# The prologue of an adjacency-attention kernel: matmul operands, loads, folds and the first normalisation rearranged

**Profiler page.** How to read it: one execution, slowest core, us unless ns; L and a number is a source line. 1 busy time by engine, 2 the same in 40 slices (tenths; PEclk the granted TensorE clock), 3 DMA queues, 4 the chain that set the end, 5 groups by cost and what they waited for, 6 DMA issues and landing times.

```text
span 2160.6 us, 29185 instructions
## 1 busy us (share of the span) xinstructions
PE 2149.6 (99%) x9452; PEld 1765.3 (82%) x9452; DVE 1552.8 (72%) x3353; ACT 774.9 (36%) x1399; POOL 623.5 (29%) x410
## 2 busy tenths in 40 slices
PE   8999999999999999999999999999999999999999
PEld 4888888888888888888888888888888888888887
DVE  6767787676877768677686776768767687776855
ACT  3233342433424234252333424334242342523321
POOL 3141421404224042330424214142240422404222
PEclk9999999999999999999999999999999999999999
DMA  5424133332333332323332333313233223233211
GB/s 132 88 79 98 39 112 63 97 78 58 98 74 81 78 78 78 78 78 90 85 84 52 95 80 84 91 42 114 58 97 78 58 98 78 78 78 78 78 40 59
DMA packets 215369, 172.02 MB, mean 80 GB/s; under 512 B 8432, under 2 KB 205040, under 8 KB 207216
## 3 DMA queue, kind: packets, MB, share of 16 engines
q1 hardware_dynamic: 210384, 168.33, 31.0%
q10 hardware_dynamic: 4896, 2.89, 0.6%
HBM read 137.63 MB, written 33.55 MB: 79 GB/s over the span
## 4 chain that ended last, share of the span: by engine, by line
PE 99%; DVE 0%; ACT 0%; DMA 0%; issue 0%; SPq 0%; DVEq 0%
PE work L717 21%; PE work L719 21%; PE work L718 21%; PE o_ps L717 11%; PE o_ps L719 11%; PE o_ps L718 11%; PE o_ps L832 1%; DMA adj_in<-in_L_gnn_Wq_w_dram 0%; PE work L723 0%; PE work L756 0%; PE work L870 0%; DVE res L613 0%; PE o_ps L807 0%; DVE prob L555 0%; PE work L839 0%; ACT mT_hi L461 0%
## 5 line engine op out<-in xcount | busy, mean ns | idle before, releaser
L641 DVE TENSOR_TENSOR prob<-e_sb,prob 128x512 f32<-128x512 f32 x256 | 219.6, 858 | 366.9 <-ACT e_sb L412 363.2
L717 PE MATMUL o_ps<-v_hi,pT_hi 128*128 128x512 f32 x1024 | 404.5, 395 | 0.0
L718 PE MATMUL o_ps<-v_lo,pT_hi 128*128 128x512 f32 x1024 | 398.9, 390 | 0.0
L719 PE MATMUL o_ps<-v_hi,pT_lo 128*128 128x512 f32 x1024 | 398.9, 390 | 0.0
L717 PE MATMUL work<-hT_hi,uT_hi 128*128 128x512 f32 x1024 | 398.3, 389 | 0.0
L718 PE MATMUL work<-hT_lo,uT_hi 128*128 128x512 f32 x1024 | 398.3, 389 | 0.0
L719 PE MATMUL work<-hT_hi,uT_lo 128*128 128x512 f32 x1024 | 398.3, 389 | 0.0
L325 POOL TENSOR_TENSOR prob_sum<-prob 128x512 f32<-128x512 f32 x32 | 41.4, 1293 | 1041.5 <-DVE prob L641 1041.5
L412 ACT ACTIVATE e_sb<-work,s_col 128x512 f32<-128x512 f32 x256 | 175.5, 686 | 456.0 <-PE work L719 456.0
L325 POOL TENSOR_TENSOR prob_sum<-prob_sum,prob 128x512 f32<-128x512 f32 x192 | 262.8, 1369 | 242.6 <-DVE prob L641 242.6
L586 DVE STREAM_TRANSPOSE prob<-adj_in 128x512 f32<-128x512 f32 x256 | 280.6, 1096 | 0.0
(11 more groups left out here) (85 smaller groups left out, 3008.5 us busy)
## 6 DMA issues: line engine op xcount, KB each, us to landing
adj_in<-in_adj_dram SPq DMA_DIRECT2D x256, 256.0 KB, 4.6
res<-in_x_dram SPq DMA_DIRECT2D x32, 1024.0 KB, 4.8
out_dram<-res SPq DMA_DIRECT2D x31, 1024.0 KB, 3.9
xn<-in_x_dram SPq DMA_DIRECT2D x122, 256.0 KB, 5.5
xn<-in_x_dram ACTq DMA_DIRECT2D x6, 256.0 KB, 11.8
adj_in<-in_L_gnn_Wk_w_dram SPq DMA_DIRECT2D x4, 256.0 KB, 7.7
adj_in<-in_L_gnn_Wq_w_dram SPq DMA_DIRECT2D x4, 256.0 KB, 8.1
res<-in_L_gnn_Wv_w_dram ACTq DMA_DIRECT2D x1, 1024.0 KB, 10.9
```

Source lines behind the costliest of these rows:

```text
L641: dve.tensor_tensor(prob[:, u % RING], e_sb[:, u % 2], prob[:, u % RING], ALU.mult).then_inc(prob_ready, 1)
L717: pe.matmul(out_ps, lhs_hi, rhs_hi, start=first, stop=False)
L718: pe.matmul(out_ps, lhs_hi, rhs_lo, start=False, stop=False)
L719: return pe.matmul(out_ps, lhs_lo, rhs_hi, start=False, stop=last)
```

**Old kernel.**

| what | before |
| --- | --- |
| measured time, median of 3 | 2163.28 us (2163.16 to 2163.29) |
| profiled execution: its time, its span | 2162.43 us, 2160.6 us |
| TensorE busy | 2149.6 us, 99% of the span |
| VectorE, ScalarE, GpSimd busy | 1552.8, 774.9, 623.5 us |
| chain that ended last | TensorE 99% |
| ScalarE normalising blocks in the loop (L392), 128x128 | 480 in 196.4 us |
| ScalarE copies of small bias results (L454 to L456) | from 42.68 us to 44.04 us |
| TensorE product of both weights with strided operands (L832) | 32 records, 30.8 us in all |
| TensorE idle inside the prologue's loads | 6.12 us at the start |

**Task.**

```python
h = maximum(layernorm(x), 0)                 # no affine part, eps 1e-5
query = h @ Wq.T + bq
key   = h @ Wk.T + bk
value = h @ Wv.T + bv
w = adj * exp(query @ key.T)                 # (16, 1024, 1024)
w = w / sum(w, axis=2)
out = x + w @ value
```

**Patch.** Only the prologue is touched; the loop's instructions stay, except that the unused result of the key terms goes to a tile of its own. The weight product takes its moving operand as it lies in memory, contiguous, and the feature permutation is made up for when ScalarE reads the product out of PSUM. The loads are shared out and ordered anew over the two queues, the folds and the bias products stand at other places in TensorE's order. In graph 0 VectorE normalises 10 and 6 blocks of the two halves and ScalarE 6 and 10 (before: VectorE 16 and 10, GpSimd 6), and the readouts of the weight product come behind the last hidden group of graph 0. In the transposes of graph 0 the ring has two places in place of four, and the third and fourth transposes of Wv use other banks. Cut to its core:

```diff
-    BY_VECTOR = 10
+    FIRST_BY_VECTOR = (10, 6)
+    FIRST_BY_SCALAR = tuple(BPH - n for n in FIRST_BY_VECTOR)
...
+        def load_wqk(queue, c):
+            rows = slice(c * P, (c + 1) * P)
+            queue.dma_start(wk_in[:, c], wk[rows, :]).then_inc(wqk_loaded[c], 16)
+            queue.dma_start(wq_in[:, c], wq[rows, :]).then_inc(wqk_loaded[c], 16)
...
-            for c in range(CH):
-                rows = slice(c * P, (c + 1) * P)
-                sp.dma_start(wk_in[:, c], wk[rows, :]).then_inc(wqk_loaded[c], 16)
-                sp.dma_start(wq_in[:, c], wq[rows, :]).then_inc(wqk_loaded[c], 16)
-                if c == 0:
-                    for g in range(2, QUADS):
-                        load_first_x(sp, 0, g)
+            load_wqk(sp, 0)
+            for g in range(2, QUADS):
+                load_first_x(sp, 0, g)
+            for g in range(QUADS):
+                load_first_x(sp, 1, g)
+            sp.dma_start(wv_in[:, :, :], wv.rearrange("(c p) d -> p c d", p=P)).then_inc(wv_loaded, 16)
+            load_wqk(sp, 3)
+            sp.dma_start(bv_rep[:, :], bv.rearrange("(a d) -> a d", a=1).partition_broadcast(P)
+                          ).then_inc(bv_loaded, 16)
...
-            reciprocal_std(0, 0)
-            reciprocal_std(0, 1)
+            for half in range(HALVES):
+                reciprocal_std(0, half)
+                pool.wait_ge(rstd_ready, half + 1)
+                shifts(norm_blocks(half))
...
-            pool.wait_ge(xn_ready, BPH)
-            for n in range(BPH + BY_VECTOR, BLOCKS):
-                pool.tensor_scalar(xn[:, n], xn[:, n], minus_mean[:, n:n + 1], rstd[:, n:n + 1],
-                                   ALU.add, ALU.mult).then_inc(xn_ready, 1)
...
+            def first_normalised(half):
+                act.wait_ge(shift_ready, half + 1)
+                normalised_relu(first_blocks_by(FIRST_BY_SCALAR, half, FIRST_BY_VECTOR[half]), first_xn_by_scalar)
+            def key_bias_rows(c):
+                act.wait_ge(wqk_loaded[c], 32)
+                act.activation(bk_rows[c], wq_in[:, c], ACT.Copy, scale=bk_col[:, c:c + 1]
+                               ).then_inc(bk_rows_ready, 1)
+            def weight_hi(e):
+                act.wait_ge(wvT_done, e + 1)
+                act.activation(wvT_hi[:, e], work[:, WV_BANK[e]], ACT.Copy).then_inc(wvT_hi_ready, 1)
...
             for g in range(2):
                 load_first_x(act, 0, g)
+            load_wqk(act, 1)
             act.dma_start(bq_col[:, :], bq.rearrange("(c p) -> p c", p=P), allow_slow_non_contiguous=True
                           ).then_inc(biases_loaded, 16)
             act.dma_start(bk_col[:, :], bk.rearrange("(c p) -> p c", p=P), allow_slow_non_contiguous=True
                           ).then_inc(biases_loaded, 16)
-            for g in range(QUADS):
-                load_first_x(act, 1, g)
-            act.dma_start(wv_in[:, :, :], wv.rearrange("(c p) d -> p c d", p=P)).then_inc(wv_loaded, 16)
-            act.dma_start(bv_rep[:, :], bv.rearrange("(a d) -> a d", a=1).partition_broadcast(P)
-                          ).then_inc(bv_loaded, 16)
+            load_wqk(act, 2)
             act.wait_ge(biases_loaded, 32)
-            for e in range(CH):
-                if e == CH - 1:
-                    for c in range(CH):
-                        act.wait_ge(wqk_loaded[c], 32)
-                        act.activation(bk_rows[c], wq_in[:, c], ACT.Copy, scale=bk_col[:, c:c + 1]
-                                       ).then_inc(bk_rows_ready, 1)
-                act.wait_ge(wvT_done, e + 1)
-                act.activation(wvT_hi[:, e], work[:, WV_BANK[e]], ACT.Copy).then_inc(wvT_hi_ready, 1)
-            for g in range(CH):
-                hidden_hi(0, g)
+            for c in range(2):
+                key_bias_rows(c)
+            first_normalised(0)
+            weight_hi(0)
+            weight_hi(1)
+            hidden_hi(0, 0)
+            key_bias_rows(2)
+            hidden_hi(0, 1)
+            hidden_hi(0, 2)
+            key_bias_rows(3)
+            hidden_hi(0, 3)
+            weight_hi(2)
+            weight_hi(3)
+            first_normalised(1)
             act.wait_ge(wb_done, 1)
             for g in range(QUADS):
                 rows = slice(g * SQ, (g + 1) * SQ)
                 act.activation(c_block[rows, :], work[rows, C_BANK, g * P:(g + 1) * P], ACT.Copy)
             act.activation(a_col[:, :], work[:, A_BANK, 0:CH], ACT.Copy)
             act.activation(bqk[:, :], work[:, A_BANK, CH:CH + 1], ACT.Copy).then_inc(wb_ready, 1)
+            for g in range(CH, GROUPS):
+                hidden_hi(0, g)
             act.wait_ge(mT_done, 1)
             for e in range(CH):
-                act.activation(mT_full[e], o_ps[:, e], ACT.Copy)
-                act.activation(mT_hi[:, e], o_ps[:, e], ACT.Copy).then_inc(mT_hi_ready, 1)
-            for g in range(CH, GROUPS):
-                hidden_hi(0, g)
+                features = o_ps[:, e].rearrange("q (p e) -> q e p", e=CH)
+                act.activation(mT_full[e].rearrange("q (e p) -> q e p", e=CH), features, ACT.Copy)
+                act.activation(mT_hi[:, e].rearrange("q (e p) -> q e p", e=CH), features, ACT.Copy
+                               ).then_inc(mT_hi_ready, 1)
...
             row_stats(range(BPH))
             mean_sums(0, 0)
-            deviations(0, sum_bank, 0)
             dve.wait_ge(consts_ready, 1)
             dve.wait_ge(biases_loaded, 32)
             for c in range(CH):
                 last = dve.tensor_scalar(bq_rep[:, c], ones[:, :], bq_col[:, c:c + 1], None, ALU.mult)
             last.then_inc(bq_rep_ready, 1)
+            deviations(0, sum_bank, 0)
             variance(0, sum_bank, 0)
             dve.wait_ge(x_loaded[1], 16 * QUADS)
             row_stats(range(BPH, BLOCKS))
             mean_sums(0, 1)
+            dve.wait_ge(rstd_ready, 1)
+            mine = first_blocks_by(FIRST_BY_VECTOR, 0, 0)
+            normalise(mine[:5])
             deviations(0, sum_bank, 1)
+            normalise(mine[5:])
             variance(0, sum_bank, 1)
-            dve.wait_ge(rstd_ready, 1)
-            normalise(range(QUADS))
-            for e in range(3):
-                wvT_low(e)
-            normalise(range(QUADS, BPH))
+            wvT_low(0)
+            wvT_low(1)
+            hidden_half(0, 0)
+            wvT_low(2)
             wvT_low(3)
-            hidden_half(0, 0)
             dve.wait_ge(rstd_ready, 2)
-            normalise(range(BPH, BPH + BY_VECTOR))
+            normalise(first_blocks_by(FIRST_BY_VECTOR, 1, 0))
             hidden_half(0, 1)
-            dve.wait_ge(mT_lo_ready, CH)
...
-                    last = pe.matmul(o_ps[:, e], by_feature(wk_in, c)[:, e], by_feature(wq_in, c),
+                    last = pe.matmul(o_ps[:, e], by_feature(wk_in, c)[:, e], wq_in[:, c],
...
+            def key_bias_row(c):
+                pe.matmul(work[:, C_BANK], bq_rep[:, c], wk_in[:, c], start=(c == 0), stop=(c == CH - 1))
...
             sum_bank = work[:, SUM_BANK_0]
             weight_product(0)
+            weight_product(1, range(3))
             pe.wait_ge(consts_ready, 9)
             fold_means(0, sum_bank, 0)
-            weight_product(1, range(2))
+            weight_product(1, range(3, CH))
             fold_variances(0, sum_bank, 0)
-            weight_product(1, range(2, CH))
+            pe.wait_ge(bq_rep_ready, 1)
+            key_bias_row(0)
+            key_bias_row(1)
             weight_product(2, range(2))
             pe.wait_ge(var_ready, 1)
             fold_means(0, sum_bank, 1)
+            weight_product(2, range(2, CH))
+            key_bias_row(2)
+            fold_variances(0, sum_bank, 1)
             pe.wait_ge(wv_loaded, 16)
+            pe.wait_ge(var_ready, HALVES)
             for e in range(3):
                 transpose_wv(e)
-            fold_variances(0, sum_bank, 1)
-            weight_product(2, range(2, CH))
+            pe.wait_ge(wqk_loaded[CH - 1], 32)
+            key_bias_row(3)
+            weight_product(3, range(2))
             pe.wait_ge(wvT_lo_ready, 1)
             transpose_wv(3)
-            pe.wait_ge(bq_rep_ready, 1)
-            pe.wait_ge(wqk_loaded[CH - 1], 32)
             pe.wait_ge(wvT_lo_ready, 2)
-            for c in range(CH):
-                pe.matmul(work[:, C_BANK], bq_rep[:, c], wk_in[:, c], start=(c == 0), stop=(c == CH - 1))
-            weight_product(3, range(3))
-            pe.wait_ge(wvT_lo_ready, 3)
             pe.wait_ge(wq_bk_ready, CH - 1)
             for e in range(CH):
                 pe.matmul(work[:, A_BANK, e:e + 1], wq_bk.rearrange("o (p e) -> o e p", e=CH)[:, e], ones[:, 0:1],
                 last = pe.matmul(work[:, A_BANK, CH:CH + 1], bq_rep[:, c], bk_col[:, c:c + 1],
                                  start=(c == 0), stop=(c == CH - 1))
             last.then_inc(wb_done, 1)
-            weight_product(3, range(3, CH))
+            weight_product(3, range(2, CH))
```

(53 more changed lines are left out.)

**After the run.** About level: a run takes 0.16% less time than it did.

| | before | after |
| --- | --- | --- |
| measured time, median of 13 runs each | 2163.16 us (2162.08 to 2163.84) | 2158.84 us (2157.92 to 2162.56) |
| profiled execution: time, span | 2162.43, 2160.6 us | 2158.84, 2157.1 us |
| TensorE busy | 2149.6 us | 2138.5 us |
| fourth V tile of graph 0 starts | 54.96 us | 51.47 us |
| from there to the end of the span | 2105.64 us | 2105.63 us |

The ratio is 0.9984, with a 95% interval of 0.9976 to 0.9992. The last two rows are read from the timelines and the spans: the whole gain of the profiled execution, 2160.6 - 2157.1 = 3.5 us, is there when the fourth V tile starts (54.96 - 51.47 = 3.49 us). TensorE's busy time fell by 11 us, three times as much. By the medians the gain is 4.3 us; the two differ because the profiled execution of the kernel before was 0.7 us under its median, and that of the changed kernel stood at its median.

What follows compares the result with a forecast made beforehand. TensorE was taken as the bound, with only the fourth V tile's start counting: 45 + 3.9 + 1.5 = 50.4 us against 54.96, a gain of 4.6, called 5 us. Forecast 2158.3 us, 8 times in 10 between 2155.3 and 2161.0.

Steps and rivals of the forecast that it cites:

- The greater chance, 0.60: Whole kernel: faster by over 0.2% had chance 0.60, within 0.2% 0.36, slower by over 0.2% 0.04.
- only the start of the fourth V tile of graph 0 counts: Prologue: TensorE runs without a gap from this tile, at 54.96 us before; the time falls only by what it comes earlier.
- most of the saved TensorE work would be idle: Weight product: 32 records shorten by 0.5 us, 16 us of TensorE work go, not all gained since other engines set the start.
- The chain of VectorE and ScalarE: Prologue: last hidden group ends near 45 us, mT readouts 3.9 and first V tile 1.5 follow, fourth tile at 50.4 us.
- The second half of x was to land 2 us earlier: Start of the chain: this load lands some 2 us earlier; VectorE's statistics, ten blocks and two folds end at about 25 us.
- The half microsecond that was added for an overlap of the readouts: Fourth V tile: a little more gain where ScalarE's readouts overlap, raising the computed 4.6 us to 5 us.
- TensorE's own arrival at the fourth tile: Prologue: first V tile at about 40.3 us in place of 44.33, TensorE itself reaching the fourth near 49 us.
- the case in which nothing is gained: Prologue: loads or two-place ring delay VectorE and ScalarE, low TensorE clock costs the rest; 2163.5 us; within 0.2% had chance 0.36.

**Why the prediction was right, and where its terms were off.**

The kernel became 0.16% faster (ratio 0.9984, 0.9976 to 0.9992; medians 2163.16 and 2158.84 us), within the forecast range of 2155.3 to 2161.0 us and 0.5 us above the forecast 2158.3. The greater chance, 0.60, had been given to a gain of over 0.2%; by the ratio the gain is a little smaller than that. How near the time came is in part luck: a gain of 5 us was forecast, the medians give 4.3 and the two traces 3.5.

- **That only the start of the fourth V tile of graph 0 counts** was right: it moved from 54.96 to 51.47 us, and from there to the end it is 2105.6 us in both kernels.
- **That most of the saved TensorE work would be idle** was right. The weight product fell from 30.8 to 18.7 us of TensorE's time, 12 us; the forecast was 16. It took every record as 0.45 us, while records at full clock took 0.47, the last four ran at a granted clock of 0.50 (0.94 us each, as long as strided ones), and the first fourteen took 0.56 us each. TensorE now waits 8.3 us for VectorE and GpSimd inside the prologue; before it waited for neither ahead of the V tiles.
- **The chain of VectorE and ScalarE** (second half of x, statistics and folds, hidden groups, readouts of the weight product, first V tile) was right in its order, and late by about 1 us from its first term on. The second half of x was to land 2 us earlier and landed 0.4 us earlier (18.81 against 19.22 us); this is the term that was mis-sized. The first hidden transposes came at 28.61 us (forecast 27.5), the last hidden group ended at 46.2 (45), and the readouts of mT took 3.8 us (3.9). With the rest behind them as forecast, the gain at the fourth tile was 3.49 us for a forecast of 4.6. The half microsecond that was added for an overlap of the readouts did not come: they run after the last hidden group, with VectorE idle for 3.70 us.
- **TensorE's own arrival at the fourth tile**, put at 49 us, was 51.0 us. Its V tiles started at 41.67 and not 40.3 us. The forecast let ScalarE's bias copies set that start, but they ended at 41.1 us, while TensorE's last four weight records, at a granted clock of 0.50 from 36 us on behind an idle of 4.58 us, lasted until 42.7 us. A low clock had been named only as part of the case in which nothing is gained. That TensorE's arrival matters was seen with the four readouts of mT moved into ScalarE's gaps: the first V tile's low part was ready 1.7 us sooner, TensorE's wait was gone, and the fourth tile still started at 51.61 us (median 2159.18 us).

**The main cause of the gain** is the 3.49 us by which VectorE and ScalarE finish graph 0's first input sooner, and neither the contiguous operand nor the new order brings it alone. With the strided operand put back into the changed kernel the time was 2164.74 us, 1.7 us slower than before, because the folds queued behind the longer products and started 3.6 and 3.9 us late. With the contiguous operand alone in the kernel before it was 2163.27 us, no gain. The reason for the second, which the prediction did not see, is contention: the earlier readouts let GpSimd's subtractions begin beside VectorE's normalisation, whose ten blocks took 5.57 us and not 2.65. With one added wait that holds GpSimd back they took 2.65 us again and the time fell to 2161.18 us, so that 1.9 of the 4.3 us are to be had without the new order. The new order steers clear of this contention, since the readouts come last; the forecast gave it no price either way, and that it did no harm there is luck. The Trainium skill, page "SBUF — State Buffer", section "SBUF: two separate sides", states that VectorE and GpSimd share one pair of ports as an exclusive lock, for which VectorE contends in a 2-port performance mode or with two SBUF inputs, and which the instruction that starts first holds to its end. For the long additions and subtractions the trace agrees, with one block per GpSimd instruction of 1.3 us in place of one per 0.27 us; beside GpSimd's power of 128x16, which lasted 3.04 us, it does not show such a hold, as four blocks took 1.11 us in all. Which mode VectorE ran in is not seen in the trace. The changed kernel runs VectorE's blocks while GpSimd does no long additions, and ScalarE takes 16 of the 32 blocks: VectorE spent 9.85 us on its 26 blocks before (1.11, 6.09 and 2.65) and 4.33 us on its 16 after (1.36, 1.36 and 1.61). With VectorE given 26 blocks again in the new order, and GpSimd still silent, the time was 2161.24 us, so that the sharing with ScalarE is worth 2.4 us of the gain (2.3 us at the fourth V tile).

**Why not more**, with 12 us of TensorE's work gone: the last hidden group is ready 7.3 us sooner than before (46.2 against 53.5 us), the readouts of mT that now stand behind it take 3.8 us of that, and TensorE's own tiles would have allowed only 0.45 us more. With the same readouts moved into gaps, VectorE was ready 1.7 us sooner and the fourth tile no sooner, so both limits have to move together.

**Why some executions gained next to nothing** (up to 2162.56 us) is not settled. Two things are seen, and in the one trace of such an execution they go together. The first is the landing of the second half of x, the longest link of the chain in the changed kernel: in that trace, of the changed kernel with filler products in TensorE's idle, it came at 22.76 us in place of 18.81, and the fourth tile started 5.5 us later. The second is the clock. In the same execution it fell to 0.56 behind TensorE's longer wait, so that 4 us became 5.5, and of the changed kernel's 13 executions the six of 2159.54 us and more had a mean granted clock of 0.997, the seven of 2158.84 us and less one of 0.998. A late landing would give both, but the landing in those executions was not seen. A low clock alone is not the whole of it: with the filler products, executions with a mean clock of 0.999 took from 2157.90 to 2162.28 us. With the strided operand back, where TensorE's folds are later than x, the times lay within 1.25 us, which fits the landing. With the third part of Wk and Wq loaded behind x they lay within 1.7 us in place of 4.6; but a kernel timed beside that one with the loads left as they were spread by only 2.4 us, so this shows little.

**What to carry to other kernels.**

When one engine's work is cut by many microseconds in a stretch that several engines share, read off the first instant behind which nothing waits any more, and add up the chain that leads to it; the gain is what that instant moves. Before moving an elementwise pass, look at what GpSimd does in the same microseconds: work that starts sooner on one engine can double the time of another. A chain that no longer queues behind a busy engine hangs on its loads, and may take over their scatter: one trace here, with the load 4 us late, lost 5.5 us. TensorE, where it now waits, can also lose clock, which eats a part of the work that was saved.

**What the runs showed of the hardware.**

- One VectorE float32 `tensor_scalar` of 128x128 took 0.26 to 0.28 us alone and 1.3 us beside GpSimd `tensor_tensor` work of 128x512, one block for each GpSimd instruction. A DMA share of 1.07 beside it did nothing (0.265 us a block), nor did GpSimd's power of 128x16 (0.28 us a block).
- A float32 product of 128x512 took 0.95 us per record with a moving operand of stride four elements (7.57 us for eight, before), and 0.47 us with a contiguous one (1.88 us for four, after), both at a granted clock of 1.00. At 0.50 they took 0.99 (3.94 us for four, with the strided operand back) and 0.94 us: the strided one hardly depended on the clock, and there the contiguous one gained next to nothing. Up to about 9 us contiguous records came 0.85 us apart though the profile shows a granted clock of 1.00; why is open. The Trainium skill, page "SBUF — State Buffer", section "Door 1: The DMA port swizzle", says that each access that crosses to a new 16-byte line pays a penalty, and with this stride every access does; the trace shows such a cost at full clock, a doubling, and no run here tried another stride.
- Reading PSUM with the same stride cost ScalarE nothing that can be seen: 0.58 us for the first readout after (L497), 0.60 us before (L460), and 0.58 us with the plain readout put back into the changed kernel.
- TensorE's granted clock fell to 0.50 (1.2 GHz) behind an idle of 4.58 us, from 36 to 42.4 us; with that idle filled it still fell, from 43.7 to 46.6 us, behind sixteen records (eight products) of one column each, as it did in the kernel before (44 to 47 us). With the second half of x sooner it was also 0.50 from 18 to 20 us, behind waits of 1.06 and 0.25 us, where the changed kernel with waits of 1.35 and 0.25 us kept 1.00.
